# Query squares from PSUM, earlier value transposes, and other places for copies at two layer norms in an eight-core decoder

## The edit

The last pair's query projection is squared by ScalarE directly from PSUM, and ScalarE, not VectorE, also copies it into `qT`. VectorE's maximum of unit 3 is put ahead of the second reading of query scales, and both scales behind it. TensorE's two `vt1` groups move from behind the last weighing to behind the first one. At the first norm ScalarE takes one values copy ahead of the logarithm, and one copy of VectorE's behind the high half of the feed-forward's input. At the second norm one pair's halves stand on either side of the transposes, and the last `vt1` group and pair 4 move behind the projections `l_qcmm` and `l_kmm`; ScalarE takes pair 4's first copy from VectorE.

```diff
@@ TensorE @@
             query_scales(1)
-            for u in range(1, NU):
+            turn_pairs(U1, 1)
+            weigh_pairs(U1, 1, 0)
+            turned1(0)
+            turned1(1)
+            for u in range(2, NU):
                 turn_pairs(U1, u)
                 weigh_pairs(U1, 1, u - 1)
             weigh_pairs(U1, 1, NU - 1)
-            turned1(0)
-            turned1(1)
             values1_pair(0)
             values_out("v1", 1, 0, x1o_w, 0, True)
             transposes(2)
...
             turned1(2)
-            for p in (2, 3):
-                values1_pair(p)
+            values1_pair(2)
+            values_out("v1", 3, 0, x1o_w, 1, True)
             transposes(3)
-            turned1(3)
-            values1_pair(4)
+            values_out("v1", 3, 1, x1o_w, 1, True)
             pe.wait_ge(xt_ready, 2)
...
             last.then_inc(l_kmm, 1)
+            turned1(3)
+            values1_pair(4)
@@ ScalarE @@
-            for i in range(NP):
+            for i in range(NP - 1):
                 squares(0, i)
...
+            last_n, last_b, _ = STEP_AT["q0", NP - 1]
+            act.wait_ge(step_mm, last_n + 1)
+            act.wait_ge(q_sum, NU - 2)
+            act_(SQ[:, 1, 2:4, :].rearrange("p h n -> p (h n)"), bank(last_b), ACT.Square).then_inc(q_sq, 1)
+            step_copy(qT[:, H - 2:H, :].rearrange("p h n -> p (h n)"), ("q0", NP - 1))
+            q_scales(1, 1.0 / HD, eps5[:, 0:1])
             turned_pairs(U1, 0)
-            q_scales(1, 1.0 / HD, eps5[:, 0:1])
+            turned_pairs(U1, 1)
             exp_pairs(U1, 2)
-            turned_pairs(U1, 1)
             exp_pairs(U1, 3)
+            turned1(0)
+            turned1(1)
             for u in (2, 3):
                 turned_pairs(U1, u)
-            turned1(0)
-            turned1(1)

             act.wait_ge(y_done, 2)
+            values_copy("v1", 0, 0)
             ln_rstd(1)
-            for half in range(2):
-                values_copy("v1", 0, half)
+            values_copy("v1", 0, 1)
...  in ffn, behind the copy to x_hi
+                if i == 0:
+                    values_copy("v1", 1, 1)
...
             turned1(2)
+            values_copy("v1", 2, 0)
             ln_rstd(2)
-            for step_ in (("v1", 2, 0), ("v1", 2, 1), ("v1", 3, 1)):
-                values_copy(*step_)
+            values_copy("v1", 2, 1)
             xt_copy(3)
-            turned1(3)
-            values_copy("v1", 4, 1)
+            values_copy("v1", 3, 1)

             act.wait_ge(l_qcmm, 1)
             act_(qcT, ps[:, 2, 0:CN], ACT.Copy).then_inc(l_qc, 1)
+            turned1(3)
+            values_copy("v1", 4, 0)
+            values_copy("v1", 4, 1)
@@ VectorE @@
-            for i in range(NP):
+            for i in range(NP - 1):
                 b = step_wait(("q0", i))
...
             softmax_divide(U1, 1)
-            query_scales(1)
-            softmax_scale(U1, 2)
-            softmax_max(U1, 3).then_inc(U1.s_free, 1)
-            softmax_scale(U1, 3)
+            softmax_max(U1, 3, beside=lambda: query_scales(1)).then_inc(U1.s_free, 1)
+            for u in range(2, NU):
+                softmax_scale(U1, u)
             for u in range(2, NU):
                 softmax_divide(U1, u)
             layer_norm(1)
-            for half in range(2):
-                values_copy("v1", 1, half)
+            values_copy("v1", 1, 0)
...
             layer_norm(2, sd0)
-            for p in range(3, 5):
-                values_copy("v1", p, 0)
+            values_copy("v1", 3, 0)
```

More of the change, by code:

```diff
@@ L1320, in _, with softmax_max @@
                 turned_keys(i)
-            def softmax_max(U, u):
+            def softmax_max(U, u, beside=None):
                 e, s = E64[:, u % 2], bank(4 + u % 2).rearrange("p (g k) -> p g k", k=T)
@@ L1328, in softmax_max @@
                 order.then(red(mx[:], s, AX.X, ALU.max))
+                if beside:
+                    beside()
                 if u >= 2:
```

## The computation

```python
x = _layernorm(x + _L0_attn_ref(x, ...))            # 16 heads of 16, one key head
x = _layernorm(x + _L0_xattn_ref(x, ctx_1024, ...))  # 16 heads of 128, queries and keys RMS-normed
x = _layernorm(x + _L0_ffn_ref(x, ...))             # 256 -> 1024, silu(gate) * up, -> 256
x = _layernorm(x + _L1_attn_ref(x, ...))            # queries through a rank of 64, window and compressed keys
x = _layernorm(x + _L1_xattn_ref(x, ctx_1024, ...))  # 16 heads of 128, 8 key heads
x = _layernorm(x + _L1_ffn_ref(x, ...))             # 256 -> 704 -> 256

def _L0_xattn_ref(hidden_states, encoder_hidden_states, Wq, Wk, Wv, Wo, gq, gk):
    q = rmsnorm((hidden_states @ Wq).reshape(B, Sq, H, D), gq)
    k = rmsnorm((encoder_hidden_states @ Wk).reshape(B, Skv, H, D), gk)
    v = (encoder_hidden_states @ Wv).reshape(B, Skv, H, D)
    attn = softmax(einsum('bqhd,bkhd->bhqk', q, k) * scale)
    return einsum('bhqk,bkhd->bqhd', attn, v).reshape(B, Sq, H * D) @ Wo
```

## Where the time went without the edit

| | before |
|---|---|
| time, median of 3 runs | 267.51 us (266.3 to 267.91) |
| time of the profiled execution | 265.91 us |
| its span on the slowest core (core 6) | 263.9 us (cores: 260.9 to 263.9) |
| TensorE matmul busy | 227.5 us (86%) |
| VectorE busy | 142.0 us (54%) |
| ScalarE busy | 114.9 us (44%) |
| GpSimd busy | 52.1 us (20%) |
| mean granted TensorE clock, lowest and highest core | 0.956 and 0.98 |

### One profiled run, no edit

One profiled execution on the slowest core, in us unless ns is written; L12 is line 12 of the kernel. 1 busy time (PEld: TensorE's weight loads), 2 busy tenths in 40 slices (PEclk: granted clock), 3 DMA queues, 4 the chain that ended last, 5 costly groups with the idle time before them and its releaser, 6 DMA issues. The chain is left out here.

```text
span 263.9 us, 4469 instructions; the slowest of 8 cores (260.9 to 263.9 us)
## 1 busy us (share of the span) xinstructions
PE 227.5 (86%) x1825; PEld 165.5 (63%) x1831; DVE 142.0 (54%) x306; ACT 114.9 (44%) x213; POOL 52.1 (20%) x52
## 2 busy tenths in 40 slices
PE   3998997999998699898997585989998799978990
PEld 1544555668766456885773353768886698744990
DVE  1547767867577905565397549353523228535334
ACT  1024444452234306555356656267552443553440
POOL 1864075900000000000000000033330000486000
PEclk9999999999999989999999998699999999998885
DMA  6999910029997940000000006300000000000001
GB/s 168 273 329 350 327 41 4 0 56 353 288 305 238 350 166 0 2 0 4 0 4 1 0 2 201 129 1 0 2 0 0 0 2 2 1 2 0 0 0 40
DMA packets 3459, 24.05 MB, mean 91 GB/s; under 512 B 528, under 2 KB 1008, under 8 KB 2160
## 3 DMA queue, kind: packets, MB, share of 16 engines
q1 hardware_dynamic: 3440, 23.78, 28.0%
HBM read 23.50 MB, written 0.26 MB: 90 GB/s over the span
## 5 line engine op out<-in xcount | busy, mean ns | idle before, releaser
L908 ACT ACTIVATE S<-ps 128x512 f32<-128x512 f32 x34 | 20.1, 593 | 39.7 <-PE ps L424 13.0
L378 POOL TENSOR_TENSOR S_r<-S,S_r 128x1024 fp32r<-128x1024 f32 x4 | 9.5, 2370 | 136.0 <-ACT S_r L1135 136.0
L450 PE MATMUL ps<-S,VT 128*64 128x256 f32 x256 | 31.7, 386 | 3.3 <-DVE S L1209 1.5
L450 PEld LDWEIGHTS ps<-S,VT 128*64 128x64 f32 x256 | 16.9, 136 | 14.6 <-issue 3.4
L684 PE MATMUL ps<-HL_r,S_r 128*128 128x256 f32 x136 | 19.5, 296 | 1.6 <-ACT HL_r L1039 0.8
L684 PEld LDWEIGHTS ps<-HL_r,S_r 128*128 128x128 f32 x136 | 18.0, 205 | 2.7 <-issue 1.4
L1209 DVE COPY S<-ps 128x512 f32<-128x512 f32 x14 | 9.6, 684 | 12.8 <-PE ps L450 12.8
L546 PE MATMUL ps<-S,PT 128*64 128x256 f32 x128 | 16.5, 409 | 0.0
L997 ACT ACTIVATE OT<-S 128x512 f32<-128x512 f32 x16 | 9.5, 623 | 15.2 <-DVE S L1361 15.2
L525 PEld LDWEIGHTS ps<-S 128*64 128x64 f32 x384 | 13.0, 145 | 4.0 <-issue 4.0
L489 PE MATMUL ps<-first,S 128*128 128x256 f32 x64 | 15.0, 386 | 0.2 <-ACT first L912 0.2
(11 more groups left out here) (194 smaller groups left out, 438.2 us busy)
## 6 DMA issues: line engine op xcount, KB each, us to landing
S<-in_x_q SPq DMA_DIRECT2D x2, 2048.0 KB, 16.9
S<-in_x SPq DMA_DIRECT2D x1, 3072.0 KB, 11.8
S<-in_l_o SPq DMA_DIRECT2D x1, 3072.0 KB, 24.1
S<-in_x_o SPq DMA_DIRECT2D x2, 1024.0 KB, 17.2
S<-in_l_comp SPq DMA_DIRECT2D x1, 2048.0 KB, 11.9
S<-in_f SPq DMA_DIRECT2D x1, 2048.0 KB, 8.1
S<-in_x_k SPq DMA_DIRECT2D x2, 512.0 KB, 8.6
S<-in_x_v SPq DMA_DIRECT2D x1, 1024.0 KB, 13.5
```

The lines of the kernel that those rows point to most:

```text
L378: g.tensor_tensor(x1q_lo[:, :, cut], x1q_w[:, :, cut], x1q_hi[:, :, cut].bitcast(F32), ALU.subtract).then_inc(q1_wlo, 1)
L450: last = mm(ps[64 * l:64 * l + 64, b, j * D:(j + 1) * D], x, o_w[:, 2 * p + l, :], start=True, stop=True, skip_group_check=True)
L908: act_(dst, bank(b), ACT.Copy).then_inc(step_free[b], 1)
```

## A guess before measuring

TensorE was taken to set the pace, broken by waits for the softmax. The terms 2.0 + 0.8 + 0.9 + about 0.3 gave 4.0 us, from 267.5 to 263.5 us, range 261.7 to 265.6 us.

## Measured

Change in run time: -1.6%.

The changed kernel takes 0.984 of the time before (95% interval 0.980 to 0.988): 263.03 us (median, 262.85 to 263.42) against 267.56 us. Runs in which one die was over 1% slower than the other at a lower clock are left out here and in the experiments, of the changed kernel three of six (278.6 to 279.2 us, two cores each at a mean clock of 0.86 to 0.88), and some of the kernel before beside the experiments as well.

What follows compares the result with a forecast made beforehand.

Steps and rivals of the forecast that it cites:

- filled pause: Softmax, ahead of the third turn: two value-transpose groups (1.99 us) almost fill TensorE's 2.17 us pause, gaining about 2.0 us.
- shorter query chain: Softmax of the last units: without VectorE's 0.69 us copy in the way, the chain moves up about 0.8 us.
- copies around the feed-forward: First norm to first silu: the 0.72 us low-half wait goes, but the table load stands behind one more copy; zero.
- wait at the second norm: Second norm: TensorE's 0.89 us wait goes, counted as 0.9 us.
- earlier rotation of the keys: Behind the second norm: VectorE's rotation starts about 3 us earlier, saving about 0.7 us, of which about 0.3 was counted.
- five more operations for ScalarE: Contrary case: five operations of some 0.6 us make ScalarE the wait at softmax and first silu; with clock loss, 268.5 us.
- reordering at the first norm: First norm: ScalarE takes the logarithm up to 0.6 us earlier, but TensorE is busy there anyway; counted as zero.
- The clock: Behind the softmax pause, core 6 alone: a reduced clock costs up to 1.6 us; with this term the time is 261.9 us.

## Looking back

### Why the prediction was right, and which of its terms were not

**The main cause.** TensorE's 2.17 us pause in the softmax of the first cross-attention was filled with 1.99 us of work that used to lie on the path behind it, and one ScalarE copy was put ahead of a logarithm, so that this work did not merely uncover another wait. These two things alone, on the old kernel, took it to 0.989 of its time, 2.9 of the 4.3 us; at full clock they make up 1.66 of 3.64 us. With everything else of the change in place and only the two value-transpose groups put back, the kernel took 0.996 of the time before, with them 0.984: 3.1 us (1.8 to 4.4 us). Of those, 1.73 us are the moved work on every core. The rest is of the size of what four of eight cores lost behind the unfilled pause at a lower clock (1.6 us); that it is this was not shown separately.

**The time and its sum.** I forecast 263.5 us from a sum of 4.0 us; the kernel took 263.03 us, and by the ratio the gain is 4.3 us (3.3 to 5.4). On cores at full clock the stretches give 3.64 us:

| term | forecast, us | measured at full clock, us |
|---|---|---|
| filled pause | 2.0 | 1.66, and only with the ScalarE copy |
| shorter query chain | 0.8 | 0.85 |
| copies around the feed-forward | 0 | 0.33 |
| wait at the second norm | 0.9 | 0.80 |
| earlier rotation of the keys | 0.3 | 0 |

The mechanism was right in the main. That the last two misses of 0.3 us, one each way, cancel is luck.

**The query chain was right.** I put the chain of maximum, exponential and division 0.8 us earlier, since VectorE no longer copies the last queries (0.69 us) ahead of it. With the query part put back alone (copy, squares and the order of maximum and scales), the stretch from the first turn to the norm went from 14.45 to 15.30 us, and nothing else moved. The forecast of five more operations for ScalarE was too many: the change gives it three of VectorE's copies, and its busy time rose by 1.9 us, from 114.9 to 116.8.

**The reordering at the first norm, counted as zero, was mis-sized.** I credited the filled pause with 2.0 us by itself, and held the norm's new order to be worth nothing, as TensorE was busy there anyway. The groups moved alone on the old kernel shortened the stretch from the norm's first addition to the feed-forward by 0.66 us only (6.20 to 5.54 us). TensorE had been busy there with the very groups that moved away; without them it met a wait of 1.25 us for a PSUM bank, whose copy stood behind the logarithm in ScalarE's program. With that copy ahead of the logarithm as well the stretch was 4.54 us; with the copy alone put back in the changed kernel it was 5.54 us again. The copy is thus worth 1.00 us behind the move. Without the move it is worth nothing: with only the groups put back, that stretch was 6.27 us, against 6.20 us before. A third part, a copy taken from VectorE ahead of the low half of the feed-forward's input, brought about 0.3 us in the feed-forward, by elimination: TensorE's 0.72 us wait for that half went, and a 0.90 us wait for the first gated product, behind a 1.28 us table load, took about half of it back.

**The wait at the second norm was the same thing again.** The 0.89 us wait that I wanted gone was for a ScalarE copy behind the logarithm; the change puts it ahead, and with the norm's old order back, the wait was 0.88 us and the stretch up to the compressed keys 10.72 instead of 9.92 us.

**The earlier rotation, put at 0.3 us, brought nothing.** I took VectorE's lateness at the compressed keys, which I put at 0.7 us, for a delay of the path. VectorE now takes the compressed keys 2.09 us behind the start of their matmuls instead of 2.33 us, 0.24 us sooner, and nothing waited for that. With the second norm's order put back, only the stretch up to the compressed keys grew (9.92 to 10.72 us); from the up-projections to the copy of the query scales it is 23.3 us with and without. TensorE has value projections to do there (1.96 us) before it needs the keys' squares.

**The clock.** I left it out of the sum and gave 261.9 us as the time with it, from a loss of up to 1.6 us on the slowest core, 6, which I took for the only one. In the profile before, two cores, 4 and 6, weighed at about 3.3 instead of 1.95 us behind the pause, and core 6 was 1.63 us longer up to the norm; after, none. So that part came true, but it could not bring 1.6 us of the whole: core 7, without that loss, was only 0.1 us shorter than core 6 (263.8 against 263.9 us). Both had lost 1.5 us late in the kernel, where their granted clock was 0.81 during the second feed-forward (20.2 against 18.6 to 18.7 us from norm to norm on the other six), and core 7 another 1.3 us in the second layer's attention; after, cores 4 and 5 had the 0.81. And the slowest core after, core 1, lost its clock in the second layer's attention, where it has the granted clock 0.77 from 143 to 158 us, core 0 the full one (columns: stretch, length, busy time of TensorE, weight loads, VectorE, ScalarE, GpSimd, then the clock):

```profile
core 0: us, PE busy (x) PEld busy (x) DVE busy (x) ACT busy (x) POOL busy (x), PEclk, DMA share, GB/s
...
143.00:158.00 15.00, 9.76 (x130) 5.99 (x126) 9.07 (x26) 9.93 (x23) 0.00 (x0) 1.00 0.12 24
core 1: us, PE busy (x) PEld busy (x) DVE busy (x) ACT busy (x) POOL busy (x), PEclk, DMA share, GB/s
...
143.00:158.00 15.00, 11.19 (x122) 7.02 (x118) 6.58 (x15) 8.38 (x17) 0.00 (x0) 0.77 0.00 1
```

That cost core 1 2.7 us (25.96 against 23.3 us from the up-projections to the copy of the query scales), behind a pause of 2.32 us that the change did not touch. Six of eight cores lost clock there in the changed kernel's profile, three before, and four to eight in those of six variants; whether the change has a part in it stays open.

### What to carry to other kernels

Work that waits for nothing but data long at hand belongs in the pause of the engine that sets the pace; look for the longest such pause, and for groups of about its length. Then follow what the moved work had been hiding: the copy that frees the next bank must not stand in its engine's program behind an operation that waits for something slow (here it cost 1.25 us at one norm and 0.89 us at the other). Measure parts by stretches between landmarks of the trace: they agree within 0.06 us between cores at full clock, while whole times of the slowest core could not show 0.8 us.

### What the runs showed of the hardware that was not expected

The same short pause takes the clock away on some cores and not on others. With a pause of 2.14 to 2.17 us ahead of the third turn, 16 matmuls behind it took 2.89 to 3.48 us on six of sixteen cores (two kernels) and 1.95 us on the other ten; the granted clock from 80 to 99 us was 0.91 and 1.00. With the pause cut to 0.21 to 0.25 us, none of 48 cores (six kernels) showed it. On core 4 of the kernel before it was 0.50 from 92 to 94 us, the lower of the two levels, 1.2 of 2.4 GHz. By the Trainium skill, "TensorE: Matmul & The Clock Gate" (Part 1: The HAM clock gate), the throttled state is the default and activity releases it; these rows agree in that the clock fell behind idle time, but not every core with that idle time lost it.

There is also a drop without idle time. On cores 6 and 7 of the kernel before the granted clock goes to 0.81 at about 238 us and stays there to 258 us, while the other six have 1.00 from 234 to 252 us; on core 6 TensorE had been busy throughout (core 6, columns as above):

```profile
234.00:237.00 3.00, 3.00 (x30) 1.87 (x26) 0.00 (x0) 0.72 (x2) 3.00 (x3) 1.00 0.03 5
237.00:240.00 3.00, 3.00 (x10) 1.16 (x6) 2.05 (x6) 0.50 (x2) 3.00 (x5) 0.87 0.00 0
240.00:243.00 3.00, 2.05 (x11) 1.25 (x11) 1.57 (x3) 1.52 (x2) 2.01 (x4) 0.81 0.00 0
```

The changed kernel shows it on cores 4 and 5, and so does the kernel with the query part put back; the profiles of the other five variants do not. It costs 1.5 us per core. What sets it off is not shown.
